# Long contiguous runs for the tap matrices and the results of a depthwise pass, and a looser border to the next pass

**Trace summary.** How to read it: one execution, slowest core, us unless ns; L and a number is a source line. 1 busy time by engine, 2 the same in 40 slices (tenths; PEclk the granted TensorE clock), 3 DMA queues, 4 the chain that set the end, 5 groups by cost and what they waited for, 6 DMA issues and landing times. The chain is left out here.

```text
span 2553.6 us, 50874 instructions
## 1 busy us (share of the span) xinstructions
PE 2318.9 (91%) x19130; PEld 1538.9 (60%) x19130; DVE 1623.3 (64%) x2941; ACT 1523.6 (60%) x2824; POOL 336.3 (13%) x196
## 2 busy tenths in 40 slices
PE   2579999999999999969999999688878999999998
PEld 2346666666666666635666666488874655655554
DVE  6677777777777777737777777411113666666665
ACT  5756666666666665427777777311116666667664
POOL 5752222222222222100000000000000000000000
PEclk7789999999999999989999999898899999999999
DMA  7748576757576756326656666599975555555553
GB/s 280 267 171 282 206 245 206 244 206 251 208 250 208 254 198 223 128 93 205 200 195 195 205 203 204 197 375 377 377 259 199 190 195 201 188 190 205 188 187 123
DMA packets 257524, 560.44 MB, mean 219 GB/s; under 512 B 13776, under 2 KB 161744, under 8 KB 256208
## 3 DMA queue, kind: packets, MB, share of 16 engines
q1 hardware_dynamic: 248208, 509.96, 57.4%
q0 software_dynamic: 9152, 48.17, 5.3%
HBM read 386.74 MB, written 171.34 MB: 219 GB/s over the span
## 5 line engine op out<-in xcount | busy, mean ns | idle before, releaser
L744 PE MATMUL pc<-xh,wdh 128*128 128x392 f16 x1536 | 508.6, 331 | 13.9 <-issue 6.7
L744 PE MATMUL pc<-xl,wdh 128*128 128x392 f16 x1536 | 509.1, 331 | 0.0
L744 PE MATMUL pc<-xh,wdl 128*128 128x392 f16 x1536 | 507.9, 331 | 0.0
L689 PEld LDWEIGHTS pm<-bg,wr 128*128 128x128 f16 x6456 | 226.7, 99 | 88.6 <-issue 32.8
L689 PE MATMUL pm<-bg,wr 128*128 128x64 f16 x6456 | 236.7, 194 | 44.5 <-DVE pm L534 32.3
L1204 PE MATMUL pq<-dq,tz 128*128 128x224 f32 x1024 | 211.1, 372 | 58.2 <-issue 34.7
L1204 PEld LDWEIGHTS pq<-dq,tz 128*128 128x128 f32 x1024 | 205.6, 202 | 63.8 <-issue 36.9
L553 DVE SCALAR_TENSOR_TENSOR xg<-pc,xg 128x392 f32<-128x392 f32 x384 | 204.2, 559 | 52.9 <-PE pc L744 44.2
L527 DVE SCALAR_TENSOR_TENSOR wdl<-pm,wdh 128x512 f16<-128x512 f32 x192 | 131.7, 687 | 166.2 <-ACT sm L405 90.7
L330 POOL TENSOR_TENSOR xl<-xw,xh 128x1568 f16<-128x1568 f32 x64 | 189.4, 2960 | 210.7 <-ACT xh L447 210.5
L744 PEld LDWEIGHTS pc<-xh,wdl 128*128 128x128 f16 x1536 | 150.6, 98 | 107.7 <-issue 3.5
(11 more groups left out here) (159 smaller groups left out, 4230.1 us busy)
## 6 DMA issues: line engine op xcount, KB each, us to landing
wr<-wpair SPq DMA_DIRECT2D x252, 512.0 KB, 3.9
vd<-dt SPq DMA_DIRECT2D x32, 1024.0 KB, 6.2
tz<-gd SPq DMA_DIRECT2D x16, 2048.0 KB, 19.2
dq<-vd SPq DMA_DIRECT2D x8, 4096.0 KB, 25.8
od<-ot SPq DMA_DIRECT2D x8, 3584.0 KB, 22.2
hq<-hd SPq DMA_DIRECT2D x32, 896.0 KB, 4.7
wt<-od SPq DMA_DIRECT2D x32, 896.0 KB, 4.8
x1s<-xg POOLq DMA_DIRECT2D x64, 392.0 KB, 3.6
```

The lines of the kernel that those rows point to most:

```text
L689: last = pe.matmul(dst, w[:, wk, jb * P:(jb + 1) * P], bg[:, gk].rearrange("p (b j) -> p b j", b=GS), start=(n == 0 and jb == 0), stop=(n ...
L744: last = pe.matmul(pc[k][:, 0:NT], wk[:, H, PH * cd + k, i, :], xk[:, i, c, k, dy:dy + IMG, :], start=(cd == 0 and wk is wdh and xk is xh) ...
```

**Starting point.**

| what | before |
|---|---|
| median time | 2556.34 us |
| time of the profiled execution | 2555.52 us |
| its span | 2553.6 us |
| TensorE busy, share of the span | 91% |
| mean granted TensorE clock | 0.961 |
| load of 16 channels' taps `tz<-gd` | x16, 2048 KB |
| load of values `dq<-vd` | x8, 4096 KB |
| store of results `od<-ot` | x8, 3584 KB |
| load for one image `wt<-od` | x32, 896 KB |
| `keys_and_values` ends, SyncE issues the first `dq` | 1639.87 us |

**Reference program.**

```python
x = x + _L0_conv_ref(_gn(x), ...)
h = _gn(x)
qkv = einsum('bchw,oc->bohw', h, qkv_w) + qkv_b
q, k, v = split(qkv)                      # 256 channels each
q, k = feature_map(q), feature_map(k)     # (relu(t) + eps)^2, divided by its norm over channels
z = einsum('bd,bdn->bn', mean_n(k), q) + eps
attn = (v k^T / N) q / z
attn = attn / rms(attn) * norm_w
dw = depthwise_conv_5x5(v_img, dwc_w) + dwc_b
out = x + proj_w @ (attn + dw) + proj_b
```

**Patch.** Three things change. The results `od` are laid out in DRAM as (group, partition, image, pixels), so that one partition's store is one run of 28,672 bytes and no longer 32 runs of 896 bytes; `attention` still reads runs of 896 bytes, now 28,672 bytes apart. A row of `gd` shrinks from 384 to 264 elements, and a partition's load of 16 channels becomes one run of 16x264 elements and no longer 16 runs of 256. The buffers `tz` and `ot` are allocated outside the passes: the first four tap loads are issued in the last three images of `keys_and_values`, and `attention` waits for the last stores of `od` ahead of its first `wt` load, and no longer at the end of `depthwise`. `attention` places `wt`, `xr` and `af` in the room of `tz`.

```diff
-GT = 3 * P
+GT = 2 * P + 8
...
-            od = nc.dram_tensor("od", (B, QC, P, NB * QW), F32).ap()
+            od = nc.dram_tensor("od", (QC, P, B, NB * QW), F32).ap()
...
 # keys_and_values, SyncE
+                if isinstance(s, int) and B - TB < s < B:
+                    if s == B - TB + 1:
+                        sp.wait_ge(g_out, 32)
+                        load_taps(sp, gd, tz, t_in, 0)
+                    load_taps(sp, gd, tz, t_in, s - (B - TB))
                 if before:
                     store_values(s - 1, 1 - par)
...
+def load_taps(sp, gd, tz, t_in, u):
+
+    src = bass.AP(gd.tensor, gd.offset + u * TC * GT, [[1, P], [1, TC * GT]])
+    sp.dma_start(tz[:, u % TB].rearrange("p c n -> p (c n)"), src).then_inc(t_in[u % TB], 16)
...
 # depthwise, SyncE
             def taps(u):
                 need(sp, d_full, TC // 2 * (u - TB + 1))
-                src = bass.AP(gd.tensor, gd.offset + u * TC * GT, [[1, P], [GT, TC], [1, 2 * P]])
-                sp.dma_start(tz[:, u % TB], src).then_inc(t_in[u % TB], 16)
+                load_taps(sp, gd, tz, t_in, u)
...
-                sp.dma_start(od[:, q].rearrange("s p m -> p s m"),
-                             ot[:, q % 2].rearrange("p s c j -> p s (c j)")).then_inc(o_out[q % 2], 16)
+                sp.dma_start(od[q].rearrange("p s m -> p (s m)"),
+                             ot[:, q % 2].rearrange("p s c j -> p (s c j)")).then_inc(o_out[q % 2], 16)
...
-            taps(0)
             values(0)
-            for u in range(1, TB):
-                taps(u)
             values(1)
...
-            for k in range(2):
-                sp.wait_ge(o_out[k], 16 * (QC // 2))
...
 # attention, SyncE
-                o = od[s] if isinstance(s, int) else od[bass.ds(s, 1)].rearrange("z q p m -> (z q) p m")
-                sp.dma_start(wt[:, par].rearrange("p (q c) j -> p q (c j)", q=QC), o.rearrange("q p m -> p q m")).then_inc(wt_in[par], 16)
+                if isinstance(s, int):
+                    o = od[:, :, s].rearrange("q p m -> p q m")
+                else:
+                    o = od[:, :, bass.ds(s, 1)].rearrange("q p z m -> p (q z) m")
+                sp.dma_start(wt[:, par].rearrange("p (q c) j -> p q (c j)", q=QC), o).then_inc(wt_in[par], 16)
...
             load(0, 0)
+            for k in range(2):
+                sp.wait_ge(od_out[k], 16 * (QC // 2))
             load_conv(0, 0)
```

More of the change, by code:

```diff
@@ L139, in mk_conv_preact @@
             kd = nc.dram_tensor("kd", (B, P, CC, C + 1), F32).ap()
-            gd = nc.dram_tensor("gd", (C, GT), F32).ap()
-            od = nc.dram_tensor("od", (B, QC, P, NB * QW), F32).ap()
+            gd = nc.dram_tensor("gd", (C + 1, GT), F32).ap()
+            od = nc.dram_tensor("od", (QC, P, B, NB * QW), F32).ap()
             wh = keep("sb", "wh", [P, CC, 4 * C], F16)
@@ L146, in mk_conv_preact @@
             pbc = keep("sb", "pbc", [P, CC], F32)
-            keys_and_values(nc, x1s, hd, vd, kd, gd, lw, rows, l1c, cst, col, mv1, dwc, wh, wl, kc, idm, pbc)
-            depthwise(nc, vd, gd, od)
-            attention(nc, x1s, hd, kd, od, out, col, wh, wl, kc, idm, pbc)
+            t_in = [keep("sem", f"t_in{k}", None) for k in range(TB)]
+            o_out = [keep("sem", f"o_out{k}", None) for k in range(2)]
+            with nc.sbuf_tensor("tz", [P, TB, TC, GT], F32) as tz:
+                keys_and_values(nc, x1s, hd, vd, kd, gd, lw, rows, l1c, cst, col, mv1, dwc, wh, wl, kc, idm, pbc, tz, t_in)
+                with nc.sbuf_tensor("ot", [P, 2, B, QW, NB], F32) as ot:
+                    depthwise(nc, vd, gd, od, tz, t_in, ot, o_out)
+                    attention(nc, x1s, hd, kd, od, out, col, wh, wl, kc, idm, pbc, tz, o_out)
 def routed_conv(nc, xv, route, wmix, consts, cols, wpair, x1s, cst, col, mv1):
@@ L793, in pairs, with keys_and_values @@
     return ((hi_w, hi_m), (hi_w, lo_m), (lo_w, hi_m))
-def keys_and_values(nc, x1s, hd, vd, kd, gd, lw, rows, l1c, cst, col, mv, dwc, wh, wl, kc, idm, pbc):
+def keys_and_values(nc, x1s, hd, vd, kd, gd, lw, rows, l1c, cst, col, mv, dwc, wh, wl, kc, idm, pbc, tz, t_in):
     eps, gavg = col[:, 0:1], cst[:, 0:P]
@@ L809, in keys_and_values @@
         gt = sb("gt", [P, CC, GT])
+        gz = sb("gz", [1, GT])
         mt = sb("mt1", [P, B * CC, 2])
@@ L888, in _ @@
             sp.wait_ge(g_ok, 1)
-            sp.dma_start(gd.rearrange("(c p) n -> p c n", c=CC), gt[:, :, :]).then_inc(g_out, 16)
+            sp.dma_start(gd[0:C].rearrange("(c p) n -> p c n", c=CC), gt[:, :, :]).then_inc(g_out, 16)
+            sp.dma_start(gd[C:C + 1], gz[:, :]).then_inc(g_out, 16)
             def slot(s, par, half, kind):
@@ L902, in _ @@
             slots(sp, slot, 1)
-            sp.wait_ge(g_out, 16)
+            sp.wait_ge(g_out, 32)
             for k in range(2):
@@ L1053, in setup_rest @@
             def setup_rest():
+                dve.memset(gz[:, :], 0.0)
                 step(dve.memset(gt[:, :, :].rearrange("p c n -> p (c n)"), 0.0))
                 first = P - 3
-                for c in range(CC):
-                    to = gt[:, c, first:first + RW * KW].rearrange("p (a b) -> p a b", a=KW)[:, :, 0:KW]
-                    last = dve.tensor_scalar(to, dr[:, c].rearrange("p (a b) -> p a b", a=KW), WS, None, ALU.mult)
+                for dy in range(KW):
+                    to = gt[:, :, first + RW * dy:first + RW * dy + KW]
+                    last = dve.tensor_scalar(to, dr[:, :, KW * dy:KW * dy + KW], WS, None, ALU.mult)
                 last.then_inc(g_ok, 1)
@@ L1136, in _, with depthwise @@
             slots(pe, slot, 1)
-def depthwise(nc, vd, gd, od):
+def load_taps(sp, gd, tz, t_in, u):
+    src = bass.AP(gd.tensor, gd.offset + u * TC * GT, [[1, P], [1, TC * GT]])
+    sp.dma_start(tz[:, u % TB].rearrange("p c n -> p (c n)"), src).then_inc(t_in[u % TB], 16)
+def depthwise(nc, vd, gd, od, tz, t_in, ot, o_out):
     with ExitStack() as ctx:
@@ L1146, in depthwise @@
         sem = lambda n: ctx.enter_context(nc.semaphore(n))
-        tz = sb("tz", [P, TB, TC, 2 * P])
         dq = sb("dq", [P, 2, B, QW, BLK])
-        ot = sb("ot", [P, 2, B, QW, NB])
         pd = [ctx.enter_context(nc.psum_tensor(f"pq{k}", [P, 512], F32)) for k in range(8)]
-        t_in, q_in, o_out = [sem(f"t_in{k}") for k in range(TB)], [sem(f"q_in{k}") for k in range(2)], [sem(f"o_out{k}") for k in range(2)]
+        q_in = [sem(f"q_in{k}") for k in range(2)]
         d_full, act_free, dve_free = sem("d_full"), sem("act_free"), sem("dve_free")
@@ L1230, in _, with attention @@
                 dve.tensor_copy(*pair(n)).then_inc(dve_free, 1)
-def attention(nc, x1s, hd, kd, od, out, col, wh, wl, kc, idm, pbc):
+def attention(nc, x1s, hd, kd, od, out, col, wh, wl, kc, idm, pbc, tz, od_out):
     ov = out.rearrange("b (c p) h w -> b p c (h w)", c=CC)
@@ L1240, in attention @@
         psum = lambda n: ctx.enter_context(nc.psum_tensor(n, [P, 512], F32))
+        room = tz[:, :, :, :].rearrange("p a b c -> p (a b c)")
+        wt = room[:, 0:2 * C * NB].rearrange("p (a c j) -> p a c j", a=2, c=C)
+        xr, af = [room[:, 2 * C * NB + k * 2 * CC * N:2 * C * NB + (k + 1) * 2 * CC * N].rearrange(
+            "p (a c n) -> p a c n", a=2, c=CC) for k in range(2)]
         hq = sb("hq", [P, 2, 2, CC, IMG * RW], F16)
         vk = sb("vkf", [P, 2, CC, C + 1])
-        wt = sb("wt", [P, 2, C, NB])
-        xr = sb("xr", [P, 2, CC, N])
         kmb = sb("kmb", [P, CC, 32])
@@ L1248, in attention @@
         sq = sb("sq", [P, CC, N])
-        af = sb("af", [P, 2, CC, N])
         aq = sb("aq", [P, CC, N])
```

**Effect.** Faster: a run takes 1.2% less time than it did.

| | before | after |
|---|---|---|
| median time | 2555.98 us (2555.19 to 2557.45, 4 runs) | 2525.11 us (2523.66 to 2527.63, 4 runs) |
| ratio, 95% interval | | 0.9881 (0.9869 to 0.9894) |
| profiled execution, time and span | 2555.52, 2553.6 us | 2527.63, 2525.7 us |
| last store of `keys_and_values` to the pass's first load | 3.7 us | 3.5 us |
| first load issued to first matmul of the pass | 19.3 us | 13.4 us |

The kernel is 30.9 us faster, and the three stretches of the depthwise pass hold all of it: 5.9 + 21.2 + 4.2 = 31.3 us. The spans of the two profiles differ by 27.9 us only, because the profiled execution after was 3.2 us behind already at the last store of `keys_and_values` (1638.90 against 1635.71 us). That is scatter between executions and not the early loads: kernels with and without them reach this point between 1635.7 and 1638.9 us.

The account below looks back on a forecast made before the run. The prediction took DMA to bound the depthwise pass; 22 us (matmuls) + 5 (start) + 5 (border) - 1 (early loads), some 31 to 33 us off 2555.98, gave 2524 us, range 2507 to 2540.

Parts of the forecast that it names:

- DMA bounds the pass, not TensorE: Depthwise pass: a group's DMA takes 30.5 us, above the 23 us TensorE needs for 128 matmuls, so DMA stays the bound.
- 400 GB/s with long runs, 30.5 us for a group: Depthwise pass: with long runs everything moves at 400 GB/s, so a group's 12.2 MB take 30.5 us, formerly 31.7.
- Four tap loads are gone from the pass, so the first groups run at TensorE's pace: Depthwise pass: 8.6 MB of tap loads leave it, first groups run at TensorE's pace; matmuls take about 223 us, 22 less.
- 5 us earlier at the start: Start of the depthwise pass: only 4 MB stand before the first matmul, no longer 6 MB, saving some 5 us.
- 5 us at the border to attention: End of depthwise: attention starts without awaiting the last store, but its first load queues behind that store; 5 us saved.
- The early loads cost 1 us or nothing: End of `keys_and_values`: early tap loads fall where DMA has room and cost about 1 us or nothing.
- The way to the other side, attention's scattered reading: Attention's loads gather 1024 scattered 896-byte runs; at 2 us for each of 32 images, about 2588 us; slower: chance 0.03.

**Why the prediction was right in sum, and which of its steps failed.**

The prediction was 2524 us; the kernel takes 2525.11 us. The main cause of the gain is the length of the runs. With results put back to 896-byte and taps to 1,024-byte runs, and all else of the change kept, the kernel took 2544.48 us, 19.4 us of the 30.9. In mid-pass the DMA engines were fully busy in either kernel, and moved 377 GB/s before, 380 with both lengths put back, 426 with long runs. A group of 32 channels, 12.1 or 12.2 MB, came every 31.9 us before and every 28.9 after. That the forecast came within 1.2 us is in part luck: two errors in it, told below, cancelled.

- **DMA bounds the pass, not TensorE.** Right. After the change too, from the third group on: DMA share 1.00 at 426 GB/s over 160 us. The Trainium skill, "DMA: Bandwidth & Descriptors", section "Specifications", gives 435 GB/s as the fabric's ceiling, which this rate comes close to. TensorE's need was put too low, though, at 23 us for a group of 128 matmuls and 186 us for all, since the counts of 8 us windows, from which it came, include the matmuls cut by the window's ends. By the timeline a group at full clock takes 24.45 us and all 1024 matmuls 194 us, still below the 28.9 us that DMA needs for a group.
- **400 GB/s with long runs, 30.5 us for a group.** The gain was sized too small: 426 GB/s, 28.9 us, so 3.0 us less for a group and not 1.2. The prediction took it near the 406 GB/s of a window in which short and long runs were mixed; slices of 4 us show the two apart, some 350 GB/s with short runs and 443 to 483 while a value load with 32 KB runs goes through. The Trainium skill, in the section "Specifications" of "DMA: Bandwidth & Descriptors", puts the least transfer for line rate at 512 bytes. Runs of 896 and 1,024 bytes were well below the long ones' rate here, so in this kernel that threshold wasn't enough.
- **"Four tap loads are gone from the pass, so the first groups run at TensorE's pace", 22 us less of matmuls.** This step failed, though the measured stretch, 21.2 us less, agrees with it. With the four loads put back into the pass, still in long runs, the matmuls took 221.9 us, no more than the 224.2 of the whole change: with early loads the queues stand idle for 15 us in all between 1658 and 1690 us, and three tap loads, 6.5 MB, take 15 us at 426 GB/s. And before the change the first two groups ran at nearly TensorE's pace already, with 1.02 us between them:

```profile
1658.74 26.78 PE L1204 MATMUL pq<-dq,tz 128*128 128x224 f32 x128 [23.58 <-DMA dq<-vd]
1686.55 24.45 PE L1204 MATMUL pq<-dq,tz 128*128 128x224 f32 x128 [1.02 <-issue]
```

After, the two took 50.53 us without a gap, 1.7 us less. Nor did the first group run at the fed pace: from the first matmul to the issue of the third group's values 27.4 us went by, where 23 were expected. About 1 us of this is the pace taken too fast; for most of the rest the engine came out of its wait at half the clock (granted 0.50 up to 1658 us, 1.2 GHz, and 0.81 up to 1662). The 21.2 us are 17.0 us of run lengths (241.2 to 224.2 us, of which the store 10 to 11 and the taps 6 to 7) and 4.2 us at the start of the pass, seen only while runs are short, which the early loads explain by the trace but no run isolates. A rate taken too low and a gain that wasn't there cancelled.
- **5 us earlier at the start.** Right, 5.9 us: the first matmul comes 13.4 us after the first load, formerly 19.3, as the first taps no longer stand ahead of the first values; with the four loads back in the pass it comes after 20.0.
- **5 us at the border to attention.** The size was right (4.2 us), the reason by half. With the wait put back the step took 15.9 us, so the loose border is worth 1.7 us; with the store in short runs it took 16.7, so the shorter store is worth 2.4. As the prediction said too, attention's first load stands behind the store: from its issue to the first matmul 12.4 us, where it was 4.5.
- **The early loads cost 1 us or nothing.** Nothing: the last four steps of `keys_and_values`, from one store of a product to another, took 52.4 us in both kernels, while the DMA share in that stretch rose from 0.44 to 0.87. Below is the stretch before and, 3 us later on its clock, after (busy time of PE, PEld, DVE, ACT, POOL, clock, DMA share, GB/s):

```profile
1583.00:1636.00 53.00, 51.38 (x237) 33.05 (x235) 36.02 (x64) 32.48 (x86) 0.00 (x0) 1.00 0.44 149
```

```profile
1586.00:1639.00 53.00, 51.56 (x238) 33.05 (x235) 36.15 (x64) 32.69 (x87) 0.00 (x0) 1.00 0.87 312
```

- **The way to the other side, attention's scattered reading.** It didn't come: a load landed in 4.9 us, formerly 4.8, and the attention pass took 631.5 us, formerly 631.1.

**What to carry to other kernels.**

Where DMA share is 1 through a stage, look at its rate in slices shorter than a transfer: a rate that swings with the kind of transfer tells which run length pays, and a mean hides it. Moving a load ahead of a stage saves only what stands before the stage's first work, unless the queues are full while the first items run; look whether they run dry there before counting the bytes. If a tensor is written by one stage and read by the next, put the long runs on the side of the stage that DMA bounds, and leave the short ones to the side that has DMA time to spare.

**What the runs showed of the hardware that wasn't expected.**

- Runs of 896 and of 1,024 bytes, far from tiny, held 16 busy DMA engines to 321 to 359 GB/s, long ones reached 372 to 477 in slices of 4 us. The tap runs start at a shift of 4 bytes for each partition, in either length, so the runs here don't tell what that shift costs. For the taps the short runs lay on nearly the same bytes as the long ones, for the store 917,504 bytes apart, and what that distance costs wasn't separated. Why the store's 896-byte runs cost 10 to 11 us and the taps' 1,024-byte runs 6 to 7, though the taps are more bytes, stays open.
- Transfers of many short runs keep the issuing engine busy. In the kernel before a store's issue took 5.8 to 6.3 us and the value load's behind it 10.9 us, though the latter has only long runs, and in mid-pass SyncE paused only between the two tap loads of a group (9.6 us in the group whose value load was issued at 1756.47), where it waits for TensorE to free a buffer; after, the two issues took 0.34 and 0.43 us. The length doesn't follow the bytes that wait: at the start of the pass three tap loads were issued in 22.98 us with short runs and in 1.60 us with long ones. With the store alone short, its own issue took 0.39 us and the value load's behind it 13 to 20 us. Whether this held up the pass beyond the rate of the queues wasn't separated.
